# Second half's down projection in three passes of rounded parts and two bursts; the order of the work redrawn

## The chip, the core and the metric

The kernel runs on one core of a Trainium2 chip. The metric is the device time in microseconds (us), lower being better. Engines are named as the profile names them: PE is TensorE (matmuls; PEld its weight loads), DVE is VectorE, ACT is ScalarE, POOL is GpSimd, SP is SyncE, which here only issues DMAs.

## What is computed

A block of a transformer on 1024 tokens of 256 features: layer norm, a linear attention with decay (16 heads of 16), an MLP, and a mixture of experts picked by product keys. The change touches the MLP's last product.

```python
xn = layernorm(x)
attn = deltanet(xn, Wq, Wk, Wv, Wg, bg, Wo, bo)        # scan over tokens, 16 heads
scores, indices = top 8 of 64 pairs out of top 8 x top 8 routing scores
ew = silu(xn . down_embed[indices]) * softmax(scores)
experts = sum_k ew_k * up_embed[indices_k]
mlp = (silu(xn @ gate_w) * (xn @ up_w)) @ down_w       # 256 -> 1024 -> 256
out = x + attn + mlp + experts
```

## The kernel before, in words

**Tiles.** Tokens lie in 8 groups (or chunks) of 128, in two halves of 512. The MLP's inner 1024 channels are 8 tiles of 128, so one half has 8 `gate` and 8 `up` products (gate 0 to 7 and up 0 to 7 are the first half's, 8 to 15 the second's). Each is 128 channels by 512 tokens.

**Two kinds of product.** The big projections split both operands into a rounded high part and a low rest (`HI`, `LO`; type fp32r) and add three products, high by high, high by low, low by high: `product` with its `PASSES` (L706). With 256 inputs (two tiles) a gate, up, `h` (experts' hidden) or `qk` product is 6 matmuls. Others take plain float32 operands, which the profile shows as two matmul records each; among them is the down projection, `down_products` (L887): for a group of 128 tokens, 8 tiles of `mid` against 8 tiles of `down`, 256 columns wide, so 16 records.

**The path of one inner tile u.** PE does gate u and up u; ACT does `silu(u)` into one of two `sil` buffers (L601); DVE's `mlp(u)` multiplies it with the up product into `mid[:, u % 8]` (L1103). After 8 tiles PE does the down products of that half's 4 groups (`d0` to `d3`, then `d4` to `d7`), and DVE's `add_down` adds each to `fin` (L1185). The last product of a group (`o`, L898 and L901: output projection and experts) follows, with `finish` (L1190) and a store.

**Order.** Nothing is scheduled at run time. `ORDER_TEXT` lists the blocks of the main loop by letter: k qk, r queries, t routing, g gate, u up, h hidden, p transposes of the experts' weights, d down, o last. Every engine walks this list and does its part of each block; tables such as `S_AT`, `Y_AT` and `AT` say after which position of the list the attention's pieces (Z denominators, T head transposes, S scores, U state update, Y outputs) and the routing's vector work are put in. Each engine runs its own queue strictly in order, with semaphores between them. `FRONT_TEXT` does the same for the part ahead of it: x are transposes of the normed tokens, k qk, v values. The engines' sequences for the front are written out by hand (`root(0)`, `plain_x(0)`, ... on ACT; `moments(0)`, ... on DVE; `rotate(0)`, ... on POOL).

**Banks.** A block writes into one of PSUM's 8 banks. In the main loop the bank is the one used longest ago out of 0 to 2 (out of 0 to 6 for the first `MANY_BANKS` positions), and PE waits until its former content has been read (`wait_read`). So a gate or up product can be two blocks ahead of ACT and DVE at most.

## Time and profile before

| | |
|---|---|
| median of 3 runs | 180.01 us (179.69 to 180.03) |
| the profiled execution's own time | 179.75 us |
| its span in the trace | 177.8 us |
| PE busy | 165.0 us, 93% |
| DVE busy | 119.7 us, 67% |
| POOL busy, ACT busy | 72.5 us, 68.8 us |

Times in the trace count from the start of the span. The difference of 1.95 us between the execution's time and its span lies around the program and is taken as fixed. A matmul's duration in the trace runs from its start to the modelled end of its drain, so matmuls overlap; what one costs is read from the distance of the starts or from the chain.

### The profile page before, as it was taken

How to read it: one execution, taken by the hardware profiler on the slowest of the kernel's cores; microseconds unless marked ns; L12 is line 12 of the kernel's file. 1: busy time of each engine (PE TensorE's matmuls, PEld its weight loads, DVE VectorE, ACT ScalarE, POOL GpSimd, SP SyncE). 2: the span in 40 equal slices, each digit the busy share in tenths (PEclk: the TensorE clock that was granted, in tenths of full speed). 3: DMA queues.
4: the chain of work that ended last, by engine and by line, in shares of the span. 5: the costliest groups of instructions: out<-in, count | busy, mean ns of one | idle time of the engine just before them, and what ended most of it. 6: DMA issues, size and time to landing. Idle time of an engine off the chain costs nothing.

```text
span 177.8 us, 4833 instructions
## 1 busy us (share of the span) xinstructions
PE 165.0 (93%) x1934; PEld 133.8 (75%) x1934; DVE 119.7 (67%) x321; ACT 68.8 (39%) x147; POOL 72.5 (41%) x89
## 2 busy tenths in 40 slices
PE   0496999999799999999999999999999999999993
PEld 0245898888567877798887878888778889888982
DVE  0689968999999999989536576837378261234210
ACT  3249998448654269001291321068213200400100
POOL 6013940099335682299500860193155159000000
PEclk9999999999999999999999999999999999999999
DMA  5999700001003002020012000010200010000101
GB/s 180 316 392 422 315 6 2 0 0 29 0 0 92 6 4 90 4 88 4 0 33 59 4 6 0 0 33 0 82 10 4 0 63 0 0 4 0 63 0 59
DMA packets 4786, 10.54 MB, mean 59 GB/s; under 512 B 567, under 2 KB 1870, under 8 KB 4638
## 3 DMA queue, kind: packets, MB, share of 16 engines
q1 hardware_dynamic: 4478, 9.86, 15.3%
q0 software_dynamic: 144, 0.33, 0.8%
q8 instruction: 15, 0.25, 0.5%
q10 hardware_dynamic: 144, 0.07, 0.2%
q14 instruction: 5, 0.04, 0.1%
HBM read 9.19 MB, written 1.06 MB: 58 GB/s over the span
## 4 chain that ended last, share of the span: by engine, by line
PE 71%; DVE 15%; ACT 7%; issue 3%; DMA 2%; ACTq 0%; DVEq 0%
PE bank L706 27%; PE bank L887 16%; PE bank L901 8%; PE bank L898 4%; PE bank L869 4%; PE bank L826 3%; PE bank L861 2%; PE bank L878 2%; PE bank L805 2%; DMA work<-x 2%; DVE tops L1028 2%; DVE up_p L329 2%; PE bank L844 2%; PE bank L795 2%; DVE stats L951 2%
## 5 line engine op out<-in xcount | busy, mean ns | idle before, releaser
L887 PE MATMUL bank<-down,mid 128*128 128x256 f32 x128 | 29.0, 382 | 0.0
L887 PEld LDWEIGHTS bank<-down,mid 128*128 128x128 f32 x128 | 24.8, 197 | 2.5
L706 PE MATMUL bank<-xnT,up_p 128*128 128x512 f32 x96 | 25.4, 403 | 0.4 <-DVE mid L1103 0.4
L706 PE MATMUL bank<-xnT,gate_p 128*128 128x512 f32 x96 | 25.1, 398 | 0.6 <-DVE mid L1103 0.6
L706 PEld LDWEIGHTS bank<-xnT,gate_p 128*128 128x128 f32 x96 | 17.6, 188 | 4.4 <-issue 1.0
L706 PEld LDWEIGHTS bank<-xnT,up_p 128*128 128x128 f32 x96 | 17.4, 189 | 4.4 <-issue 1.0
L422 POOL TENSOR_TENSOR qz<-phi,zt 128x256 f32<-128x256 f32 x8 | 7.3, 906 | 30.5 <-DVE zt L1114 30.5
L601 ACT ACTIVATE sil<-bank 128x512 f32<-128x512 f32 x16 | 9.6, 597 | 21.7 <-PE bank L706 21.5
L706 PE MATMUL bank<-early_p,xnT 128*128 128x272 f32 (+1 forms) x84 | 15.9, 339 | 0.5 <-DVE early_p L339 0.5
L408 POOL TENSOR_TENSOR ropeA<-ropeA,phi 128x256 f32<-128x256 f32 x16 | 13.3, 854 | 7.3 <-DVE phi L986 7.3
L901 PE MATMUL bank<-ue,coef 128*128 128x256 f32 x64 | 15.1, 379 | 0.0
L706 PEld LDWEIGHTS bank<-early_p,xnT 128*128 128x128 f32 x84 | 12.7, 188 | 2.2 <-DVE early_p L339 0.7
L1144 DVE TENSOR_TENSOR early<-bank,cst 128x256 f32<-128x256 f32 x32 | 11.8, 415 | 3.7 <-PE bank L826 3.6
L1103 DVE TENSOR_TENSOR mid<-sil,bank 128x512 f32<-128x512 f32 x16 | 10.8, 672 | 4.6 <-issue 2.2
L622 ACT ACTIVATE yT<-bank 128x128 f32<-128x128 f32 x16 | 3.6, 283 | 25.7 <-PE bank L869 25.7
L901 PEld LDWEIGHTS bank<-ue,coef 128*128 128x128 f32 x64 | 12.2, 191 | 1.6
L706 PE MATMUL bank<-xnT,deT 128*128 128x512 f32 x48 | 12.8, 408 | 0.0
L1190 DVE TENSOR_TENSOR phi<-bank,phi 128x256 f32<-128x256 f32 x8 | 3.4, 420 | 13.0 <-PE bank L901 13.0
L1185 DVE TENSOR_TENSOR phi<-bank,phi 128x256 f32<-128x256 f32 x8 | 3.4, 423 | 12.6 <-PE bank L887 12.6
L472 POOL TENSOR_TENSOR prob<-prob,yw 128x512 f32<-128x512 f32 x8 | 11.1, 1393 | 1.8 <-DVE prob L1093 1.8
L429 POOL TENSOR_TENSOR phi<-phi,qscale 128x256 f32<-128x256 f32 x8 | 5.0, 620 | 16.1 <-DVE qscale L1133 16.1
L992 DVE SCALAR_TENSOR_TENSOR phi<-ropeA,phi 128x512 f32<-128x512 f32 x8 | 6.9, 869 | 6.4 <-ACT ropeA L595 6.4
(145 smaller groups left out, 307.2 us busy)
## 6 DMA issues: line engine op xcount, KB each, us to landing
work<-x SPq DMA_DIRECT2D x4, 256.0 KB, 5.5
prob<-w_gu SPq DMA_DIRECT2D x2, 512.0 KB, 10.2
mid<-w_gu SPq DMA_DIRECT2D x2, 512.0 KB, 11.1
down<-w_down SPq DMA_DIRECT2D x1, 1024.0 KB, 13.4
phi<-x SPq DMA_DIRECT2D x4, 256.0 KB, 3.6
out<-phi SPq DMA_DIRECT2D x4, 256.0 KB, 2.7
carry<-carried SPq DMA_DIRECT2D x7, 128.0 KB, 3.2
early<-w_vr SPq DMA_DIRECT2D x1, 528.0 KB, 8.2
```

Source lines behind the costliest of these rows:

```text
L408: g.tensor_tensor(a[:, :, s, :], a[:, :, s, :], b[:, :, 1 - s, :], ALU.add).then_inc(S["rot_ready"], 1)
L422: g.tensor_tensor(qz[:], phi[:, c, 0:HID], zt[:, c % 2], ALU.mult).then_inc(S["qz_ready"], 1)
L472: g.tensor_tensor(prob[:, b], prob[:, b], yw[:, q].unsqueeze(1).broadcast_to([P, NXI, NKEY]), ALU.mult).then_inc(S["prob1_ready"], 1)
L601: a.activation(sil[:, u % 2], place("gate", u)[:], ACT.Silu).then_inc(S["silu_ready"], 1)
L706: mm = t_.matmul(out_, lhs(a), rhs(b), start=i == 0, stop=i == n - 1)
L869: mm = t_.matmul(output_at[s][TILE * tile:TILE * tile + TILE, u * SUB:(u + 1) * SUB], vpad[own, c, 4 * u + tile, o * D:o * D + TILE], sc[o ...
L887: mm = t_.matmul(place("down", g)[:, 0:HID], mid[:, m, group_cols(g, HT)], down[:, m, :], start=m == 0, stop=m == MC - 1)
L898: t_.matmul(o, yT[:, k, group_cols(g, HT)], wo[:, k, :], start=k == 0, stop=False)
L901: mm = t_.matmul(o, coef[:, g % 2, e, :], ue[:, e, :], start=False, stop=e == EC - 1)
L992: v.scalar_tensor_tensor(phi[:, t, :], ropeA[:, t % ROPES], 1.0, phi[:, t], ALU.min, ALU.add).then_inc(S["phi_ready"], 1)
L1103: v.tensor_tensor(mid[:, u % MC, :], sil[:, u % 2], place("up", u)[:], ALU.mult).then_inc(S["mlp_ready"], 1)
L1144: v.tensor_tensor(sc[:, c % 2, tile, :].rearrange("p (i n) -> p i n", n=SUB), score_bank[tile][:, 0:2 * P].rearrange("p (i n) -> p i n", n ...
```

## The change

The diff has three parts.

First, the second half's down projection (d4 to d7) goes from plain float32 to `product`, in three passes of fp32r parts, and each group of tokens is done in two bursts of four inner tiles: `a4` to `a7` (kind `part`) take tiles 0 to 3 once up 11 is through, `d4` to `d7` take tiles 4 to 7 once up 15 is. For that `mlp(u)` for u of 8 and more only multiplies in place into `sil`; ACT's `mid_hi(u)` writes the rounded part into `mid_r`, DVE's `mid_lo(u)` the rest. `down_hi` (4 ACT copies into columns of `xnT` that nobody reads any longer) and `down_lo` (4 DVE subtractions, in place of `down`) split the weights, once. A part's result is added to `fin` by `add_part`, so each group of the second half has two additions. The first half's down products stay as they were.

```diff
+            def mid_hi(u):
+                act.wait_ge(S["prod_ready"], u - MC + 1)
+                if u < MC + 4:
+                    act.wait_ge(S["d_done"], GPH)
+                else:
+                    act.wait_ge(S["d_done"], 2 * GPH)
+                a.activation(mid_part(u, HI), sil[:, u % 2], ACT.Copy).then_inc(S["mid_hi"], 1)
...
+                for j in range(4):
+                    a.activation(xnT[:, j // 2, j % 2, 0:2 * HID], down[:, 2 * j:2 * j + 2, :].rearrange("p m n -> p (m n)"), ACT.Copy).then_inc(S["down_split"], 1)
...
+            def part_products(g, first):
+
+                what = "part" if first else "down"
+                wait_place_free(pe, what, g)
+                pe.wait_ge(S["mlp_ready"], MC + 4 if first else 2 * MC)
+                pe.wait_ge(S["down_split"], 5)
+                own = range(0, 4) if first else range(4, MC)
+                mm = product(place(what, g)[:, 0:HID], [(lambda a, m=m: mid_part(m, a)[:, group_cols(g, HT)], lambda b, m=m: down_w(m, b)) for m in own])
+                mm.then_inc(S["d_done"], 1)
...
                 if u >= MC:
-                    dve.wait_ge(S["d_done"], GPH)
-                elif u >= 4:
+                    v.tensor_tensor(sil[:, u % 2], sil[:, u % 2], place("up", u)[:], ALU.mult).then_inc(S["prod_ready"], 1)
+                    return
+                if u >= 4:
...
+            def mid_lo(u):
+                dve.wait_ge(S["mid_hi"], u - MC + 1)
+                v.tensor_tensor(mid_part(u, LO), sil[:, u % 2], mid_part(u, HI).bitcast(F32), ALU.subtract).then_inc(S["mlp_ready"], 1)
```

Second, the main loop's list and nearly all its tables are new, among them `MANY_BANKS` (2 becomes 14) and the lags at which `mid_hi` and `mid_lo` follow an up product (1 and 2 positions).

```diff
-ORDER_TEXT = """r0 r1 t0 g0 t1 k3 u0 g1 u1 h0 h1 g2 u2 u3 g3 u4 g4 g5 h2 g6 k4 k5 h3 u5 u6 g7 u7 k6 d0 d1 d2 g8 d3 u8 g9 g10 p0
-u9 u10 p1 g11 o0 g12 k7 u11 p2 u12 p3 o1 g13 h4 h5 g14 u13 g15 u14 o2 u15 h6 h7 o3 p4 d4 d5 p5 o4 d6 p6 o5 p7 d7 o6 o7"""
+ORDER_TEXT = """k3 r0 r1 t0 t1 u0 g0 g1 u1 g2 u2 g3 u3 h0 h1 g4 h2 g5 g6 u4 k4 u5 k5 g7 u6 u7 k6 h3 d0 d1 d2 p0 d3 g8 g9 u8 u9 g10 u10
+g11 p1 u11 g12 o0 a4 g13 a5 a6 o1 p2 a7 p3 k7 u12 u13 g14 h4 g15 u14 u15 h5 h6 d4 h7 o2 d5 o3 p4 d6 p5 o4 p6 d7 o5 p7 o6 o7"""
...
-MANY_BANKS = 2
+MANY_BANKS = 14
```

Third, the front is in another order: k0 and k1 no longer stand together, the split of the v and query weights (`vr_lo`) moves from DVE to POOL, two of the eight normalisations (3 and 5) from DVE to ACT, DVE takes the second block's moments ahead of the first block's scale, POOL splits the first gate weights between `rotate(0)` and `rotate(1)`, and the loads of x 1, headrows and down are issued earlier.

```diff
-FRONT_TEXT = "x0 x1 k0 k1 x2 x3 v0 v1 x4 x5 x6 k2 x7 v2 v3 v4 v5 v6 v7"
+FRONT_TEXT = "x0 x1 k0 x2 k1 x3 x4 x5 v0 k2 v1 x6 x7 v2 v3 v4 v5 v6 v7"
...
             weights_hi()
+            vr_lo(pool, g)
             rotate(0)
+            split_weights(pool, g, 0)
             rotate(1)
-            split_weights(pool, g, 0)
             rotate(2)
```

**Where rows move, place one: POOL's front.** Before, POOL's queue ahead of the main loop reads as follows; L401 rounds the v weights, L408 are the rotations (two instructions each), L329 the split of gate weights, L415 the first key scale.

```order
L401 CAST early_p<-early 128x800
L408 ISA
L408 TENSOR_TENSOR ropeA<-ropeA,phi 128x32x8 x4
L329 TENSOR_TENSOR gate_p<-prob,gate_p 128x2x512
L408 TENSOR_TENSOR ropeA<-ropeA,phi 128x32x8 x2
L415 TENSOR_TENSOR phi<-phi,rdec 128x256
```

In the changed kernel (L366 is `vr_lo`, L435 the rotations, L356 the gate weights' split) it reads:

```order
L428 CAST early_p<-early 128x800
L366 ISA
L366 TENSOR_TENSOR early_p<-early,early_p 128x800
L435 TENSOR_TENSOR ropeA<-ropeA,phi 128x32x8 x2
L356 TENSOR_TENSOR gate_p<-prob,gate_p 128x2x512
L435 TENSOR_TENSOR ropeA<-ropeA,phi 128x32x8 x4
```

The split of the gate weights now stands ahead of the second rotation, and the v weights' split ahead of the first.

**Place two: DVE at the start of the second half.** Before, around up 9, up 10 and up 11 (L1103 is `mlp`, L1144 the score masks, L1179 the experts' coefficients, L1093 the experts' mask):

```order
L1179 TENSOR_TENSOR coef<-bank,work 128x512
L1093 TENSOR_TENSOR prob<-yrank,xcount 128x512
L1103 TENSOR_TENSOR mid<-sil,bank 128x512 x2
L1144 TENSOR_TENSOR early<-bank,cst 128x256 x4
L1179 TENSOR_TENSOR coef<-bank,work 128x512
L1093 TENSOR_TENSOR prob<-yrank,xcount 128x512
```

In the changed kernel, from the product of up 8 (L1168) on; L1176 is `mid_lo`, L1183 `down_lo`, L1225 the masks, L1161 the experts' mask, L1260 the coefficients:

```order
L1168 TENSOR_TENSOR sil<-sil,bank 128x512
L1225 TENSOR_TENSOR early<-bank,cst 128x256 x2
L1168 TENSOR_TENSOR sil<-sil,bank 128x512
L1176 TENSOR_TENSOR mid_r<-sil,mid_r 128x512
L1183 TENSOR_TENSOR down_r<-down,xnT 128x512 x4
L1161 TENSOR_TENSOR prob<-yrank,xcount 128x512
L1168 TENSOR_TENSOR sil<-sil,bank 128x512
L1176 TENSOR_TENSOR mid_r<-sil,mid_r 128x512
L1225 TENSOR_TENSOR early<-bank,cst 128x256 x2
L1176 TENSOR_TENSOR mid_r<-sil,mid_r 128x512
L1260 TENSOR_TENSOR coef<-bank,work 128x512
```

The multiplications of the second half are each followed by a subtraction two positions later, and the four weight subtractions stand behind the first of them.

**Place three: PE ahead of the last burst.** Before, from up 15's predecessor to d4 and d5 (L706 split products, L795 Z, L826 scores, L878 p, L887 down, L898 and L901 the last product):

```order
L706 MATMUL bank<-xnT,up_p 128x512 x6
L706 MATMUL bank<-xnT,deT 128x512 x12
L795 MATMUL bank<-phi,cst 128x256
L898 MATMUL bank<-wo,yT 128x256 x2
L901 MATMUL bank<-ue,coef 128x256 x4
L826 MATMUL bank<-ring 64x128 x16
L878 MATMUL bank<-cst,prob 128x128 x4
L887 MATMUL bank<-down,mid 128x256 x16
```

In the changed kernel, from up 14 and up 15 to the beginning of d4 (L759 split products, L858 T, L848 Z):

```order
L759 MATMUL bank<-xnT,up_p 128x512 x12
L759 MATMUL bank<-xnT,deT 128x512 x6
L858 MATMUL bank<-cst,phi 128x128 x4
L759 MATMUL bank<-xnT,deT 128x512 x6
L848 MATMUL bank<-phi,cst 128x256
L759 MATMUL bank<-xnT,mid_r 128x256
L759 MATMUL bank<-down_r,mid_r 128x256
L759 MATMUL bank<-xnT,mid_r 128x256 x2
```

Between up 15 and the first down product of the half there now stand two `h` products, T and Z; before there were also an `o` block, the scores and p4.

## Rows read from the trace of the kernel before

**Rows 1.** The page's first row: busy time, share of the span, instructions of each engine

```profile
PE 165.0 (93%) x1934; PEld 133.8 (75%) x1934; DVE 119.7 (67%) x321; ACT 68.8 (39%) x147; POOL 72.5 (41%) x89
```

**Rows 2.** By stage: busy us (count) of PE, PEld, DVE, ACT, POOL; clock, DMA

```profile
6.30:14.50 8.20, 7.09 (x17) 3.42 (x17) 6.81 (x22) 3.71 (x8) 0.85 (x1) 1.00 1.03 374
14.50:28.20 13.70, 12.64 (x81) 11.03 (x82) 11.86 (x21) 13.36 (x37) 8.04 (x7) 1.00 0.52 206
28.20:48.60 20.40, 19.41 (x93) 15.56 (x92) 19.70 (x99) 12.80 (x20) 10.10 (x11) 1.00 0.02 6
48.60:74.60 26.00, 25.70 (x457) 19.72 (x457) 25.25 (x55) 13.07 (x28) 12.96 (x16) 1.00 0.11 34
74.60:175.00 100.40, 100.13 (x1290) 84.03 (x1290) 53.94 (x121) 24.10 (x52) 37.54 (x44) 1.00 0.06 20
```

**Rows 3.** The chain that ended last: start, length, what

```profile
28.30 0.21 DVE yrank L998
...
47.79 0.69 DVE mid L1103
...
48.61 1.61 PE bank L706 x6
...
74.59 7.11 PE bank L887 x32
...
106.26 0.86 PE bank L898 x4
107.12 1.73 PE bank L901 x8
...
113.89 1.38 PE bank L706 x6
...
121.52 0.44 PE bank L805 x4
...
144.84 6.91 PE bank L887 x32
```

**Rows 4.** PE's waits: us in total, times, longest

```profile
PE bank L714 <- ACT xn L553: 1.1, 1, 1.1
PE bank L706 <- DVE mid L1103: 1.0, 2, 0.6
```

**Rows 5.** PE in order of time: start, us to the last modelled end, what

```profile
8.01 5.56 PE L748 MATMUL bank<-early,phi 128*128 128x512 f32 x8 [0.61 <-DVE phi L969]
...
19.86 4.76 PE L706 MATMUL bank<-early_p,xnT 128*128 128x272 f32 x36
24.45 2.94 PE L706 MATMUL bank<-xnT,early_p 128*128 128x512 f32 x12
```

**Rows 6.** Groups by form: busy us, mean ns, idle time before and its releaser

```profile
L887 PEld LDWEIGHTS bank<-down,mid 128*128 128x128 f32 x128 | 24.8, 197 | 2.5
L706 PEld LDWEIGHTS bank<-early_p,xnT 128*128 128x128 f32 x84 | 12.7, 188 | 2.2 <-DVE early_p L339 0.7
L1103 DVE TENSOR_TENSOR mid<-sil,bank 128x512 f32<-128x512 f32 x16 | 10.8, 672 | 4.6 <-issue 2.2 <-PE bank L706 1.6 <-ACT sil L601 0.8
L1144 DVE TENSOR_TENSOR early<-bank,cst 128x256 f32<-128x256 f32 x32 | 11.8, 415 | 3.7 <-PE bank L826 3.6
L601 ACT ACTIVATE sil<-bank 128x512 f32<-128x512 f32 x16 | 9.6, 597 | 21.7 <-PE bank L706 21.5
L339 DVE TENSOR_TENSOR early_p<-early,early_p 128x800 fp32r<-128x800 f32 x1 | 1.0, 957 | 0.0
```

**Rows 7.** POOL in order of time, the front

```profile
16.01 3.01 POOL L408 TENSOR_TENSOR ropeA<-ropeA,phi 128x256 f32<-128x256 f32 x4 [3.87 <-DVE phi L986]
19.19 3.19 POOL L329 TENSOR_TENSOR gate_p<-prob,gate_p 128x1024 fp32r<-128x1024 f32 x1 [0.17 <-ACT gate_p L585]
```

**Rows 8.** ACT in order of time, the front's end

```profile
21.82 0.72 ACT L594 ACTIVATE phi<-ropeA 128x512 f32<-128x512 f32 x1
...
26.15 0.56 ACT L579 ACTIVATE vpad<-bank 128x256 f32<-128x256 f32 x1
```

More of the change, by code:

```diff
@@ L90, in before, with adds @@
     return sum(at < n or same and at == n for at in places)
+def adds(g):
+    return g + 1 if g < GPH else g + 1 + GPH
 def ahead(c):
@@ L121, in sb, with shared @@
             return ctx.enter_context(nc.sbuf_tensor(name, shape, dt))
+        def shared(name, shape):
+            with nc.sbuf_tensor(name, shape, F32) as t:
+                return t
         def sem(name):
@@ L135, in build @@
         yT = sb("yT", [P, HG, HT])
-        mid = sb("mid", [P, MC, HT])
+        mid = shared("mid", [P, MC, HT])
+        mid_r = sb("mid_r", [P, MC, HT], F32R)
         ring = sb("ring", [P, 2, 2 * HG * P + 2 * HG * P])
@@ L187, in stage, with mid_part, down_w @@
             return (prob2[:, w] if w < 2 else mid2[:, w - 2]).rearrange("p (k n) -> p k n", k=KC)
+        def mid_part(u, part):
+            return mid_r[:, 2 * (u % 4) + part, :]
+        def down_w(m, part):
+            if part == LO:
+                return down_r[:, m, :]
+            return xnT[:, m // 4, m // 2 % 2, m % 2 * HID:m % 2 * HID + HID]
         sil = sb("sil", [P, 2, HT])
@@ L294, in wait_read @@
             elif kind == "up":
-                eng.wait_ge(S["mlp_ready"], j + 1)
+                if j < MC:
+                    eng.wait_ge(S["mlp_ready"], j + 1)
+                else:
+                    eng.wait_ge(S["prod_ready"], j - MC + 1)
+            elif kind == "part":
+                eng.wait_ge(S["fa_ready"], j + 1)
             elif kind == "h":
@@ L675, in _ @@
                     features(ORDER[n - LAG["feat"]][1])
+                if n >= LAG["hi"] and ORDER[n - LAG["hi"]][0] == "up" and ORDER[n - LAG["hi"]][1] >= MC:
+                    mid_hi(ORDER[n - LAG["hi"]][1])
+                if n == AT["down_hi"]:
+                    down_hi()
                 if kind == "gate":
@@ L924, in _ @@
                     prob_transposes(i)
+                elif kind == "part":
+                    part_products(i, True)
                 elif kind == "down":
-                    down_products(i)
+                    if i < GPH:
+                        down_products(i)
+                    else:
+                        part_products(i, False)
                 else:
@@ L1099, in mlp, with down_lo @@
                 if u >= MC:
-                    dve.wait_ge(S["d_done"], GPH)
-                elif u >= 4:
+                    v.tensor_tensor(sil[:, u % 2], sil[:, u % 2], place("up", u)[:], ALU.mult).then_inc(S["prod_ready"], 1)
+                    return
+                if u >= 4:
                     dve.wait_ge(S[f"gu{2 + (u - 4) // 2}_lo"], 1)
                 v.tensor_tensor(mid[:, u % MC, :], sil[:, u % 2], place("up", u)[:], ALU.mult).then_inc(S["mlp_ready"], 1)
+            def mid_lo(u):
+                dve.wait_ge(S["mid_hi"], u - MC + 1)
+                v.tensor_tensor(mid_part(u, LO), sil[:, u % 2], mid_part(u, HI).bitcast(F32), ALU.subtract).then_inc(S["mlp_ready"], 1)
+            def down_lo():
+                dve.wait_ge(S["d_done"], GPH)
+                dve.wait_ge(S["down_split"], 4)
+                for j in range(4):
+                    own = slice(2 * j, 2 * j + 2)
+                    op = v.tensor_tensor(down_r[:, own, :].rearrange("p m n -> p (m n)"), down[:, own, :].rearrange("p m n -> p (m n)"), xnT[:, j // 2, j % 2, 0:2 * HID].bitcast(F32), ALU.subtract)
+                op.then_inc(S["down_split"], 1)
             def key_sums(c):
@@ L1271, in _ @@
                     mlp(i)
+                if n >= LAG["lo"] and ORDER[n - LAG["lo"]][0] == "up" and ORDER[n - LAG["lo"]][1] >= MC:
+                    mid_lo(ORDER[n - LAG["lo"]][1])
+                if n == AT["down_lo"]:
+                    down_lo()
                 if kind == "qk":
@@ L1277, in _ @@
                     coef_product(i)
+                if kind == "part":
+                    add_part(i)
                 if kind == "down":
```

107 lines of the change are left out of this document (61 added, 46 removed).

## The prediction, made before the changed kernel ran

> **What bounds the kernel now.** I read the page's first row [rows 1], then the busy time by stage [rows 2], then the chain [rows 3]. PE is busy 93% of the span, and the stages say where the rest is: from 74.6 us to the end PE is busy 100.13 of 100.40 us, while DVE works 53.94 of them. In this stretch the time is the sum of PE's work, nothing else. From 48.6 to 74.6 us PE is at 25.70 and DVE at 25.25 of 26.0: both full, so a wait in either is felt. From 28.2 to 48.6 us DVE is at 19.70 of 20.40, and the chain lies on DVE there (its first piece shown is the decay's bias at 28.30, its last `mlp(3)` at 47.79); it passes to PE at 48.61 and stays there to the end [rows 3]. Before 28.2 us PE idles 1.11 us from its first matmul to 14.5 us and 1.06 us after that, and ACT is full (13.36 of 13.70) [rows 2]. PE's waits with a cause are small: 1.1 us on a normalised tile by ACT, 1.0 us on `mlp` in the main loop [rows 4].
>
> So what shortens a PE block after 74.6 us comes off the end one to one; what moves in the front counts only through what DVE hands on at about 28 us.
>
> **Part one, the three passes on PE.** Removed: for each of d4 to d7, 16 records at 6.91/32 = 0.216 us (the piece at 144.84 us) [rows 3], 3.46 us a group. Added: for each group two bursts of 4 tiles by 3 passes, 24 fp32r matmuls of 256 columns. The trace has this kind at two other widths. At 272 columns 36 of them start from 19.86 to 24.45: 4.59/36 = 0.1275 us. At 512 columns a block of 6 takes 1.38 us (the piece at 113.89), 0.230 us each [rows 3]. A straight line through the two gives 0.120 us at 256 columns; the 272-column value itself is the upper bound, and half of the 512-column value, 0.116, the lower one. I take 0.121, as 256 is nearly 272. A group then costs 24 x 0.121 = 2.90 us, 0.56 less than before; four groups give **-2.2 us** (bounds -1.6 and -2.7). That each group now ends two accumulations, not one, I charge with 0.02 us four times: -2.1.
>
> At this place a rule of the Trainium skill is worth weighing. The row shows pairs of load and matmul every 0.1275 us although a load alone lasts 188 ns on average [rows 5, 6]: the load for the next matmul lies under the present one. The Trainium skill, TensorE: Matmul & The Clock Gate, Part 3 (The mechanism), says that a weight load overlaps a running matmul only when it goes to another row group, and all loads here are of full height. By that rule a pair would be the sum of both. By the row it is not, since 0.1275 is less than the load's own duration.
>
> **Part two, what feeds the bursts.** The trace has no `mid_hi`, `mid_lo` or `down_lo`; the nearest rows are the silu of the same size, 597 ns, and the multiplication of the same size, 672 ns [rows 6]. Added on DVE: 8 `mid_lo`, 4 subtractions of `down_lo` and 4 more additions of 256 columns, 0.42 each by the mask of that width [rows 6]: 12 x 0.67 + 1.7 = 9.7 us. Added on ACT: 8 `mid_hi` and 4 of `down_hi`, 12 x 0.6 = 7.2 us. After 74.6 us DVE has 46 us free and ACT 76 [rows 2], so the amount is covered; the question is delay.
>
> *First burst.* a4 needs `mid_lo(11)`. Between up 11 and a4, PE has gate 12 (1.39) and o0 (0.86 + 1.73 = 2.59), 3.98 us [rows 3]. The path up 11, product, `mid_hi`, `mid_lo` is 0.67 + 0.60 + 0.67 = 1.94 us, and DVE has a pair of masks (twice 0.42) in between: 2.8 us. It fits with about 1 us to spare. Behind `mid_lo(11)` stand DVE's `finish(0)` and the additions of the parts, which nobody needs at once. The 2.7 us of `down_lo` stand ahead of the product of up 10, and up 11 needs that bank. From the end of up 8 on DVE has two products, the subtraction for 8, `down_lo` and the product of up 10: with its wait for up 9, 1.39 + 0.67 + 0.67 + 2.7 + 0.67 = 6.1 us. PE meanwhile does up 9, g10, Y3, up 10, T4, g11, S4, U4 and p1: four blocks of 1.39 alone are 5.6 us, and the attention's pieces bring it to about 9. Hidden.
>
> *Second burst.* d4 needs `mid_lo(15)`. Behind up 15 PE has h5, T6 (0.44), h6 and Z7 (about the same): 3.65 us [rows 3]. The path is again 1.94, with an experts' mask (about 0.7) in DVE's queue ahead of it: 2.6 us. It fits with 1 us. Both `sil` buffers are held longer (until `mid_lo`, two positions on), so silu(14) waits for `mid_lo(12)`; the bank of g14 is asked for by up 14, after h4, g15, Y5 and U5, over 4 us later. Cost 0, bounds 0 and +2.
>
> **Part three, front and early loop.** Taken off DVE: the split of 800 columns (0.96) and two normalisations of 256 columns (0.42 each by the mask's row) [rows 6]. But DVE is then short of input, not of time: what it hands on at 28 us depends on ACT's last v copy, at 26.15 before [rows 8]. On ACT the second feature step waits for `rotate(1)`, which POOL now does behind the gate split. Before, both rotations ran from 16.01 to 19.02, and the split took 3.19 [rows 7]. Now the first rotation ends near 17.5, the split near 20.7, the second rotation near 22.2; ACT's second feature step, at 21.82 before, thus starts at 22.2, and the last `xnT_hi` now stands behind it instead of ahead. ACT also has two normalisations more (half a microsecond each, estimated from the silu's 0.6 for twice the columns and a fixed part). I make ACT's last v copy 27.9 at its end, against about 26.5, so the decay's bias starts near 27.9 against 28.2. It no longer stands behind DVE's 1.2 us split of up weights, which is where the lost time comes back. Moments 1 ahead of scale 0 delays PE's first matmul by 0.6 us; the wait is spent before ACT is full.
>
> From there DVE has the same list as before up to `mlp(3)`, except that the indices, the count and the first query weights (2.6 us) now come after it and feature 3 (0.7) before: `mlp(3)` ends at about 46.5, and PE reaches g4 then, with up 4 (1.39) not yet done, which it was at 48.61 before. That is ahead by 0.7 us. But silu(6), which frees the bank of up 5, waits for `mlp(4)`, and that now stands behind the pair sums, about 2.5 us of DVE work; I find up 5 delayed by about 0.5. Sum at d0: 0, bounds -1.5 and +3. The seven banks for 14 positions let PE run ahead of DVE, yet DVE is full, so they only shift who waits.
>
> **The sum.** On the profiled execution: 179.75 - 2.1 + 0 + 0 = 177.65. The median of the runs is 0.26 higher than it, so **177.9 us**, 1.2% less.
>
> **Rivals.**
> *The early loop gains too (0.16).* PE's idle time after its first matmul and ahead of 74.6 us is 1.11 + 1.06 + 0.99 + 0.30 = 3.5 us [rows 2], and k0 and k1 took 5.56 us to the last drain [rows 5], where eight passes of 512 columns at twice the down products' 0.216 take 3.5. If the new order wins 1.8 of this: 176.1. For it speaks that DVE loses 1.8 us of work; against, that ACT, full there, gains 1.
> *The bursts wait (0.16).* The slack is only about 1 us at a4 and d4, by queues added up. If another DVE piece slips between, each burst waits 0.7 or so: 179.3.
> *The front is late (0.13), and the change ends slower.* One mechanism: POOL's split of 800 columns. DVE takes 0.96 us for it; POOL took 3.19 us for 1024 columns [rows 7], so 2.5 us here, ahead of the first rotation. With POOL's rotations, ACT's second feature step, the last `xnT_hi` and the v copies strung behind it, a delay of the decay's bias beyond 2.1 us eats the gain; at 5 us it is 181.0. Against it: POOL sat idle for 3.87 us ahead of its first rotation [rows 7], and 2.5 fits in there.
> *Three passes cost as much (0.06).* At 0.144 us a matmul, the gain is nil: 180.0. The 0.1275 at 272 columns speaks against it, a token stride of 2 in the loaded `mid` for it, though the loads of the same stride in the old down products show 197 ns against 188.
> *Loads are not hidden (0.01).* Then a pair is 0.12 + 0.19 us, a group 7.4, four groups +16 us: 195.7. This is what the rule quoted above would do; the 0.1275 us row excludes it nearly.
>
> **How the numbers follow.** The forecast has 0.48, its own range being 177.0 to 178.9 (the bounds of the pass price, and half a microsecond of early shift). Changes of up to 0.2% (0.36 us) can hardly be told from none. Faster: 0.47 of the forecast, 0.16, half of the waiting bursts 0.08, 0.01, sum 0.72. Same: 0.01 + 0.04 + 0.01 + 0.04 = 0.10. Slower: 0.04 + 0.12 + 0.01 + 0.01 = 0.18. The range of eight in ten leaves out the better half of the first rival (below 175.9) and the worse half of the late front (above 180.9).
>
> **What would show it.** Right: matmuls of the bursts start 0.12 us apart, a burst taking 1.45; PE busy 2.1 less; d0 starts at 74.6 or within a microsecond of it; no wait of a burst on `mid_r` over 0.3 us; the chain on PE from about 47 us to the end. Wrong: starts 0.14 apart or more; the decay's bias on DVE later than 29; a wait on `mid_r` or `sil` in PE's list of over 1 us; DVE in the chain after 75 us.

## The result and the profile after

The changed kernel is slower: **181.23 us** as the median of 16 runs (180.02 to 182.43), against 179.65 us for the kernel before (16 runs, 179.15 to 180.33), a ratio of 1.0084 with an interval of 1.0064 to 1.0103. The forecast was 177.9 us. The profiled execution took 180.29 us (span 178.5), so it lies at the fast end of its own runs, while that of before (179.75) lies in the middle of them.

The page's first row, to be held against [rows 1]:

```profile
PE 163.6 (92%) x1966; PEld 132.1 (74%) x1966; DVE 128.9 (72%) x334; ACT 79.1 (44%) x163; POOL 77.7 (44%) x90
```

PE has 1.4 us less to do and DVE 9.2, ACT 10.3 us more. The stages, cut at the same events as [rows 2] (decay's bias on DVE, g4 on PE, d0, and here up 15 as well):

```profile
27.20:47.15 19.95, 19.38 (x96) 15.94 (x95) 17.48 (x92) 16.57 (x25) 8.59 (x10) 1.00 0.03 8
47.15:76.50 29.35, 27.74 (x432) 20.49 (x432) 26.45 (x59) 12.54 (x28) 14.27 (x15) 1.00 0.10 29
76.60:131.20 54.60, 54.13 (x753) 45.66 (x753) 42.44 (x88) 17.60 (x37) 30.01 (x33) 1.00 0.07 19
131.20:140.70 9.50, 9.40 (x161) 7.29 (x161) 7.54 (x18) 6.31 (x9) 5.70 (x7) 1.00 0.13 43
140.70:175.60 34.90, 34.89 (x442) 30.17 (x442) 14.93 (x35) 7.16 (x20) 5.03 (x7) 1.00 0.05 17
```

The first d0 matmul starts at 76.5 us, against 74.5 before; from there to the end PE is full as before. PE's idle time between the bias and d0 went from 1.3 us (0.99 + 0.30) to 2.2 (0.57 + 1.61), and PE also has more to do in between, 47.1 us of work against 45.0. The chain of the work that ended last (start, length, what), its front, the early loop and the second half:

```profile
9.00 0.75 DVE stats L1019 x2
...
16.13 1.42 POOL ropeA L435 x2
17.54 2.37 POOL gate_p L356
19.91 1.44 POOL ropeA L435 x2
21.38 0.64 ACT phi L622
...
36.53 1.03 POOL pair L463
...
40.03 1.28 ACT L629
...
42.46 1.28 ACT L623
...
44.41 1.28 ACT L629
...
46.33 0.70 DVE mid L1172
...
47.17 2.99 PE bank L759 x12
...
76.59 3.66 PE bank L950 x16
...
123.61 1.45 PE bank L759 x12
...
138.67 1.28 ACT L675
139.97 0.61 ACT work L675
...
140.62 3.02 PE bank L759 x12
...
159.44 1.45 PE bank L759 x12
```

Three things are to be seen. The bursts (x12, L759) take 1.45 us each, as forecast. Ahead of g4 the chain, which lay on DVE before [rows 3], crosses POOL and three function table loads of ACT (1.28 us each). And at 138.67 a fourth load stands ahead of an `h` silu on which up 15 waits. Who waits between 47 and 77 us on PE, and between 27 and 77 on DVE (us in total, times, longest):

```profile
PE bank L858 <- POOL phi L456: 0.7, 1, 0.7
PE bank L759 <- DVE mid L1172: 0.6, 1, 0.6
PE bank L848 <- DVE upd L1236: 0.4, 1, 0.4
```

```profile
DVE den L1208 <- POOL qz L449: 1.3, 1, 1.3
DVE zt L1195 <- PE bank L848: 0.7, 1, 0.7
DVE yrank L1079 <- PE bank L814: 0.7, 1, 0.7
DVE phi L1060 <- ACT ropeA L623: 0.6, 1, 0.6
DVE tops L1091 <- ACT route L599: 0.5, 1, 0.5
```

Before, DVE had a single wait of 0.4 us there. Now it is busy 43.9 of 49.3 us, where it was at 44.85 of 46.3 [rows 2].

### The profile page after: what moved, and what is told of

It reads as the page before. It is cut to its first block, busy times and chain, and to the rows that moved or that the text cites. A ratio compares the mean times of both kernels' runs of the same rounds, so it can differ in the third digit from the quotient of the medians.

```text
span 178.5 us, 4949 instructions
## 1 busy us (share of the span) xinstructions
PE 163.6 (92%) x1966; PEld 132.1 (74%) x1966; DVE 128.9 (72%) x334; ACT 79.1 (44%) x163; POOL 77.7 (44%) x90
## 4 chain that ended last, share of the span: by engine, by line
PE 66%; DVE 10%; ACT 8%; POOL 5%; issue 4%; DMA 4%; SPq 1%; DVEq 0%; ACTq 0%; POOLq 0%
PE bank L759 32%; PE bank L950 8%; PE bank L964 8%; PE bank L961 4%; DMA work<-x 4%; PE bank L922 3%; PE bank L879 3%; POOL ropeA L435 2%; PE bank L931 2%; PE bank L914 2%; PE bank L848 2%; PE bank L858 2%; ACT L629 1%; POOL gate_p L356 1%; ACT phi L622 1%
## 5 line engine op out<-in xcount | busy, mean ns | idle before, releaser
L759 PE MATMUL bank<-xnT,up_p 128*128 128x512 f32 x96 | 25.7, 405 | 0.1
L759 PE MATMUL bank<-xnT,gate_p 128*128 128x512 f32 x96 | 25.2, 401 | 0.6 <-DVE mid L1172 0.6
L759 PEld LDWEIGHTS bank<-xnT,gate_p 128*128 128x128 f32 x96 | 17.7, 188 | 4.6 <-issue 1.0
L435 POOL TENSOR_TENSOR ropeA<-ropeA,phi 128x256 f32<-128x256 f32 x16 | 13.4, 862 | 16.5 <-DVE phi L1054 16.5
L759 PEld LDWEIGHTS bank<-xnT,up_p 128*128 128x128 f32 x96 | 17.2, 188 | 4.5 <-ACT work L675 0.5
L759 PE MATMUL bank<-early_p,xnT 128*128 128x272 f32 (+1 forms) x84 | 16.4, 343 | 0.2 <-ACT yrank L609 0.2
L499 POOL TENSOR_TENSOR prob<-prob,yw 128x512 f32<-128x512 f32 x8 | 12.1, 1510 | 6.4 <-DVE prob L1161 6.4
L950 PE MATMUL bank<-down,mid 128*128 128x256 f32 x64 | 14.8, 384 | 0.0
L759 PEld LDWEIGHTS bank<-early_p,xnT 128*128 128x128 f32 x84 | 12.5, 188 | 2.0 <-issue 0.8
L1278 DVE TENSOR_TENSOR phi<-bank,phi 128x256 f32<-128x256 f32 x8 | 3.4, 423 | 14.6 <-PE bank L964 14.6
L1225 DVE TENSOR_TENSOR early<-bank,cst 128x256 f32<-128x256 f32 x32 | 11.8, 411 | 2.8 <-PE bank L879 2.7
L759 PE MATMUL bank<-xnT,mid_r 128*128 128x256 f32 x64 | 13.4, 294 | 0.2 <-issue 0.2
L656 ACT ACTIVATE ring<-bank 128x256 f32<-128x256 f32 x8 | 3.1, 383 | 23.4 <-PE bank L858 23.4
L950 PEld LDWEIGHTS bank<-down,mid 128*128 128x128 f32 x64 | 12.2, 196 | 1.3 <-issue 0.2
L449 POOL TENSOR_TENSOR qz<-phi,zt 128x256 f32<-128x256 f32 x8 | 6.8, 853 | 13.2 <-DVE zt L1195 11.9
L759 PE MATMUL bank<-xnT,deT 128*128 128x512 f32 x48 | 12.2, 392 | 0.0
L767 PE MATMUL bank<-cst,xn 128*128 128x128 f32 x16 | 3.5, 325 | 8.4 <-DVE xn L1285 6.1
L759 PEld LDWEIGHTS bank<-xnT,mid_r 128*128 128x128 f32 x64 | 10.6, 196 | 0.7 <-issue 0.6
```

Of the source, the lines that this page charges most:

```text
L435: g.tensor_tensor(a[:, :, s, :], a[:, :, s, :], b[:, :, 1 - s, :], ALU.add).then_inc(S["rot_ready"], 1)
L449: g.tensor_tensor(qz[:], phi[:, c, 0:HID], zt[:, c % 2], ALU.mult).then_inc(S["qz_ready"], 1)
L499: g.tensor_tensor(prob[:, b], prob[:, b], yw[:, q].unsqueeze(1).broadcast_to([P, NXI, NKEY]), ALU.mult).then_inc(S["prob1_ready"], 1)
L759: mm = t_.matmul(out_, lhs(a), rhs(b), start=i == 0, stop=i == n - 1)
L950: mm = t_.matmul(place("down", g)[:, 0:HID], mid[:, m, group_cols(g, HT)], down[:, m, :], start=m == 0, stop=m == MC - 1)
L1225: v.tensor_tensor(sc[:, c % 2, tile, :].rearrange("p (i n) -> p i n", n=SUB), score_bank[tile][:, 0:2 * P].rearrange("p (i n) -> p i n", n ...
```

## The experiments

All ratios are to the kernel before, run on the same chip beside each. With it stand the start of the decay's bias on DVE and that of d0, from the profiles, and PE's idle time between the two.

| kernel | median us | ratio (interval) | bias | d0 | idle |
|---|---|---|---|---|---|
| before | 179.65 | 1 | 28.2 | 74.5 | 1.3 |
| changed | 181.23 | 1.0084 (1.0064 to 1.0103) | 27.2 | 76.5 | 2.2 |
| changed, again | 181.07 | 1.0072 (1.0042 to 1.0102) | 28.6 | 77.8 | 2.2 |
| new front alone | 180.62 | 1.005 (1.0024 to 1.0076) | 28.2 | 76.0 | 0.95 |
| without new front | 181.63 | 1.0118 (1.0072 to 1.0163) | 28.3 | 78.0 | 4.6 |
| front freed of x | 179.91 | 1.001 (0.9992 to 1.0028) | 26.3 | 75.5 | 2.2 |
| T1's scale first | 180.73 | 1.0084 (1.0057 to 1.0111) | 27.2 | 76.8 | |
| both mended | 180.14 | 1.0032 (1.0007 to 1.0057) | 26.7 | 76.3 | |
| passes in before's list | 187.91 | 1.0426 (1.0394 to 1.0458) | | | |
| the same, parts sooner | 192.52 | 1.0671 (1.0626 to 1.0716) | | | |
| changed list, no passes | 182.18 | 1.0161 (1.0129 to 1.0192) | 27.3 | 76.5 | 2.2 |
| joined | 177.58 | 0.989 (0.9876 to 0.9905) | 28.0 | 74.3 | |
| joined, h4 first | 177.13 | 0.9876 (0.9861 to 0.9891) | 27.8 | 74.2 | |
| joined, new front | 177.54 | 0.9886 (0.9853 to 0.992) | 27.0 | 74.8 | 0.95 |
| joined, many banks | 177.2 | 0.9864 (0.9842 to 0.9886) | 27.9 | 74.2 | 1.3 |
| Z1 sooner | 182.25 | 1.0145 (1.0114 to 1.0177) | 28.0 | 78.4 | |
| new first 15 blocks | 180.18 | 1.004 (1.0021 to 1.0058) | 28.5 | 77.6 | 4.3 |
| new blocks 16 to 28 | 178.9 | 0.9953 (0.9932 to 0.9974) | 28.2 | 75.5 | 2.5 |
| first 15, feature 3 sooner | 180.66 | 1.0073 (1.0051 to 1.0095) | 27.7 | 77.6 | 3.9 |
| changed, feature 3 sooner | 180.28 | 1.0045 (1.0025 to 1.0065) | 28.2 | 77.2 | 2.0 |

**The changed kernel again**, with no edit.

> The changed kernel as it is, for a second trace and as the measure of the three runs beside it. Both theories: about 1.008 of the kernel before. Theory one (the loss is fixed, by waits that the new order makes ahead of d0): d0 starts near 76.5 us in this trace too. Theory two (the loss varies from run to run, by something in the front such as the arrival of the x blocks): PE's first v or k product and the decay's bias start at another time here than in the first trace, by half a microsecond or more.

181.07 us, with runs from 180.03 to 182.26. In its profile the second pair of moments starts at 11.24 us and not at 10.01, since x arrived later, and d0 is 1.3 us later than in the first profile. From the bias to d0 it is 49.3 us in both profiles. So the first profile showed only half a microsecond of the loss because its x came early. That the arrival of x makes the wider spread of the changed kernel is likely and not shown: the kernel freed of x below still spreads over 1.8 us.

**The new front alone**: the kernel before, with `FRONT_TEXT` and the engines' front sequences of the changed one.

```diff
-FRONT_TEXT = "x0 x1 k0 k1 x2 x3 v0 v1 x4 x5 x6 k2 x7 v2 v3 v4 v5 v6 v7"
+FRONT_TEXT = "x0 x1 k0 x2 k1 x3 x4 x5 v0 k2 v1 x6 x7 v2 v3 v4 v5 v6 v7"
...
```

> The kernel before with only the new front (its order, its banks, the engines' hand-written sequences and the order of the loads). Theory one, main loop to blame: ratio 0.995 to 1.003, as DVE gets the decay's bias up to 1 us sooner and PE the same blocks up to 1.5 us later. Theory two, front to blame: ratio 1.006 or more, with the runs spread over 2 us as those of the changed kernel are.

Slower by 0.9 us. In the profiled execution, one of the slowest of its twelve (181.23 us), PE waits 0.86 us on ACT's normalisation, and then runs k1 at half its pace. PE in order of time, from 8 us:

```profile
8.02 3.75 PE L751 MATMUL bank<-early,phi 128*128 128x512 f32 x4 [0.61 <-DVE phi L972]
12.64 0.69 PE L717 MATMUL bank<-cst,xn 128*128 128x128 f32 x2 [0.86 <-ACT xn L554]
13.12 3.62 PE L751 MATMUL bank<-early,phi 128*128 128x512 f32 x4
```

In [rows 5] k0 and k1 stood together and took 5.56 us; here they take 3.75 + 3.62. The slow k1 isn't a mark of the new front: in the changed kernel, and in the joined kernel with the new front, k1 takes 1.88 us. What these profiles share with this one is read behind the bias: d0 comes 47.8 us after it here, 46.3 in the kernel before, and PE is busy for 46.9 us of the stretch instead of 45.0. Some of PE's front work now stands behind the bias.

**The changed kernel without its new front** (the same piece of the diff taken back).

> The changed kernel with the front of the kernel before; main order, seven banks and the three passes stay. Theory one: as slow as the changed kernel, ratio 1.005 to 1.012, with PE waiting on a query scale and on mlp between 47 and 63 us. Theory two: ratio 0.992 to 1.000, runs within 1.2 us of one another.

Slower still. PE idles 4.6 us between bias and d0: 1.7 us ahead of beta's transposition (it now stands third in the list, before fifth, and with the old front DVE's decay isn't ready so soon), 1.2 on a silu, 1.0 on POOL's query scale. So the new early list fits the old front badly.

**Passes in the list of before**: the changed kernel with `ORDER_TEXT`, tables and front of before, `a4` to `a7` put in behind up 12.

```diff
-... u12 p3 o1 g13 ...
+... u12 a4 a5 a6 a7 p3 o1 g13 ...
```

With a4 and a5 behind p2 and a6 and a7 behind p3 the engines' queues wait for one another in a circle, so there is no time for that placing. In the one that ran, two biases of `fin` are also moved ahead, since the parts need them.

> The three passes in two bursts in the list of before: a4 to a7 stand behind u12, two biases of fin are moved ahead (positions of up 9 and p1) since the parts need them, all other tables keep their blocks; front of before. If a pass costs 0.12 us and the bursts are fed in time: 2.1 us less, at most 0.6 given back for a4 standing close behind up 11, ratio 0.988 to 0.992. If the feeding of the bursts is what makes the change slow: 1.000 or more, with waits on mid_r or sil in PE's list.

Much slower, at a place neither theory gave. DVE's queue, then PE's, around a4 (start, length; in brackets the wait ahead and its cause):

```profile
118.03 0.42 DVE L1205 TENSOR_REDUCE den<-qz 128x16 f32<-128x256 f32 x1 [0.61 <-POOL qz L449]
...
119.99 1.12 DVE L1173 TENSOR_TENSOR mid_r<-sil,mid_r 128x512 fp32r<-128x512 f32 x1
```

```profile
121.21 0.56 PE L756 MATMUL bank<-xnT,mid_r 128*128 128x256 f32 x1 [4.07 <-issue]
```

`mid_lo(11)` stands behind 4 us of DVE's queue: the coefficients, the next chunk's denominators and query weights (0.61 us of waiting for POOL among them) and the product of up 12. PE idles 4.07 us and then runs at a lower clock level. This is the rival of the waiting bursts, at nearly six times its price. It shows that the passes do not pay at this place of the old list; other places were not tried.

**The same with both parts one position sooner** for tiles 8 to 11.

```diff
-                if n >= LAG["lo"] and ORDER[n - LAG["lo"]][0] == "up" and ORDER[n - LAG["lo"]][1] >= MC:
-                    mid_lo(ORDER[n - LAG["lo"]][1])
+                for u in range(MC, 2 * MC):
+                    if n == ORDER.index(("up", u)) + LAG["lo"] - (u < MC + 4):
+                        mid_lo(u)
...
```

> The list of before with the bursts put in behind u12, as two runs ago, where PE stood 4 us ahead of a4 because DVE's rest of up 11 was queued behind chunk 5's query weights; here the rounded part and the rest of up 8 to 11 are each taken one position sooner. If that queue was the cause: the 4 us wait goes, ratio 0.992 to 1.005. If another wait for POOL or ACT stands behind it: still 1.02 or more.

My mend made it worse by 4.6 us. The wait ahead of a4 is gone (it starts at 122.42, right behind up 12), and others stand in its place. ACT's `mid_hi` now waits 6.0 us for DVE's product, which stands behind the four subtractions of `down_lo` (4.85 us); ACT's copy into `ring` stands behind `mid_hi`, and PE waits 5.1 us for it ahead of the scores at 108.01. Between the bursts PE waits 0.9, 2.9 and 1.8 us for DVE. The granted clock is 0.50 from 106.7 to 113.3 and from 130.4 to 140.1 us. The only profile is of the slowest of its six executions (194.77), so how much of the 4.6 us each wait makes in the median stays open.

**The front freed of x**, in the changed kernel.

```diff
-            moments(2)
-            scales(1)
+            scales(1)
+            moments(2)
...
-            root(2)
-            normalise(3)
             normalise(2)
+            normalise(3)
+            root(2)
```

> The changed kernel, with DVE taking scale 1 ahead of the moments of x blocks 2 and 3, and ACT normalising groups 2 and 3 ahead of the root that needs x 3. Theory one (the new front puts every normalisation behind the arrival of x 2 and x 3, which comes at 9 us in one execution and at 11 in another): x2's transposes start near 11.3 us, 1 to 2 us less than the changed kernel as median, ratio to before 0.997 to 1.003. Theory two (POOL's queue, gate split ahead of the second rotation, holds ACT's second feature step anyway): at most 0.5 us gained, ratio 1.005 or more, ACT waiting on POOL's rotation.

1.3 us better than the changed kernel; the bias starts at 26.3. (One of the 12 executions took 405.59 us; nothing on record tells why, and the median hardly depends on it.) In the order of the change DVE waits 1.39 us for x in front of work that is ready:

```profile
9.00 0.75 DVE L1019 BATCH_NORM_STATS2 stats<-work 128x6 f32<-128x256 f32 x2 [1.39 <-DMA work<-x]
```

**T1's query scale first**: POOL's count and weighing, and DVE's sums, moved behind it, alone and with the front freed.

```diff
-AT = dict(... sums=19, ... weigh=17, count_x=16, ...)
+AT = dict(... sums=20, ... weigh=18, count_x=18, ...)
```

> The changed kernel, with POOL scaling chunk 1's queries ahead of the expert counts and pair weights (moved to position 18), and DVE multiplying up 4 ahead of the pair sums (moved to 20). Theory one (PE waits for these two between 55 and 63 us): the waits of 0.7 on POOL's scale and 0.4 on the update go, 1.0 to 1.5 us less than the changed kernel, ratio 1.000 to 1.003. Theory two (DVE is full there, so another wait takes their place): 0.3 us or nothing gained.

> Both edits of the two kernels beside it. If both causes are right and add up: 2.5 us less than the changed kernel, ratio 0.994 (0.990 to 0.998). If DVE is the bound up to d0 whatever the front hands on: no better than the better of the two.

Neither gains. The wait on POOL's scale is still 0.6 us, and a wait of 0.8 us of PE on DVE's mask comes up instead.

**The changed list without the passes**: plain float32 products, still in two bursts, `mlp` writing `mid` for all tiles.

```diff
-                mm = product(place(what, g)[:, 0:HID], [(lambda a, m=m: mid_part(m, a)[:, group_cols(g, HT)], lambda b, m=m: down_w(m, b)) for m in own])
+                for m in own:
+                    mm = t_.matmul(place(what, g)[:, 0:HID], mid[:, m, group_cols(g, HT)], down[:, m, :], start=m == own[0], stop=m == own[-1])
```

> The changed kernel, front and order as they are, but with the second half's down products in plain float32 (still in two bursts, nothing split). Theory one (the passes save what the rows say and feeding them costs nothing): 2.1 us slower than the changed kernel, ratio to before 1.019 (1.016 to 1.022). Theory two (DVE's and ACT's added work eats the gain): 1 us or less slower than the changed kernel, ratio 1.013 or less.

182.18 us, profiled span 180.1 against 178.5 at the same bias and d0: the passes with all their feeding gain 1.6 us. That lies between the two theories. The stretches of the two profiles show where the rest is: from d0 to the last `finish` this kernel takes 100.75 us and the changed one 99.10, but the pair of up 14 and up 15 takes 3.03 us here and 3.40 there. So the bursts save 2.0 us, and 0.4 of it is given back at up 15.

**Joined**: front, list and tables of before up to d0, those of the changed kernel from d0 on; and the same with ACT's `features(7)` moved behind the silu of h4.

```diff
                 if kind == "h":
                     expert_silu(i)
+                if ORDER[n - LAG["feat"]] == ("qk", 7):
+                    features(7)
```

> Front, list and tables of before up to d0, list and tables of the changed kernel with the three passes from d0 on (the same 28 blocks stand ahead of d0 in both lists). If the loss lies ahead of d0 and the passes give 2.1 us less 0.35 for the wait of up 15: d0 starts near 74.5 us, 1.8 us less than before, ratio 0.990 (0.987 to 0.993). If the second half's bursts are what costs: 0.998 or more, with d0 at 74.5 all the same.

> The kernel beside it, with ACT's feature step of chunk 7 (two table loads) moved behind the silu of h4 instead of ahead of it. If the 0.35 us before up 15 is ACT's queue: a further 0.3 to 0.5 us, ratio 0.988. If silu 15, now later, takes its place: no change.

1.1% and 1.24% faster than before: the late part of the change does what the prediction said, and all of the loss is made ahead of d0. The second kernel removes what was left at up 15. The intervals of the two overlap, so this rests on the profiles: the pair of up 14 and up 15 is 0.39 us shorter. In the changed kernel ACT, and PE's weight loads, read there in order of time:

```profile
135.60 0.60 ACT L629 ACTIVATE sil<-bank 128x512 f32<-128x512 f32 x1 [1.36 <-DVE mid_r L1176]
...
138.67 1.28 ACT L675 ACT_TABLE_LOAD   x1
139.97 0.60 ACT L675 ACTIVATE work<-bank 128x512 f32<-128x512 f32 x1
```

```profile
140.62 1.23 PEld L759 LDWEIGHTS bank<-xnT,up_p 128*128 128x128 f32 x6 [0.53 <-ACT work L675]
```

ACT's queue is late by two things: silu 14 stood 1.36 us until `mid_lo(12)` had freed its buffer, and feature 7 with its two table loads stands between it and the silu of h4. In the kernel without the passes the same queue stands at the same times, but PE comes 0.9 us later and doesn't wait.

The pair of up 14 and up 15 in the joined kernel, and with h4 first:

```profile
136.13 3.42 PE L756 MATMUL bank<-xnT,up_p 128*128 128x512 f32 x12
```

```profile
136.03 3.03 PE L758 MATMUL bank<-xnT,up_p 128*128 128x512 f32 x12
```

**Joined with the new front** (freed of x), and **with `MANY_BANKS` 14**.

> The fastest kernel so far (front and list of before up to d0, the changed list from there, h4's silu first) with the new front, mended so that no normalisation waits for x 2 or x 3. If the new front hands on the decay's bias 1.5 us sooner and DVE, full up to d0, passes it on: d0 near 73, 1.0 to 1.5 us less, ratio 0.979 to 0.983. If the front's gain on DVE is lost because PE gets through its own front blocks later: no gain or up to 1 us worse, ratio 0.987 to 0.993.

> The fastest kernel so far with seven banks for the first 14 positions instead of 2. If banks were what makes the changed list slow up to d0: slower here too, 0.992 or more. If they only shift who waits while DVE is full: the same within 0.2%, PE's two waits on mlp of 1.0 us in sum gone or moved, d0 still 46.3 us behind the decay's bias.

The front hands on the bias 0.8 us sooner and d0 comes 0.6 later; the time doesn't gain, and its spread grows to 177.04 to 178.98, where the slowest has a mean clock of 0.990 and the others 0.998 or more. The banks do nothing for good or bad.

**Z1 two positions sooner.**

```diff
-Z_AT = (7, 16, 20, 27, 30, 44, 54, 61)
+Z_AT = (7, 14, 20, 27, 30, 44, 54, 61)
```

> The changed kernel with chunk 1's denominators at position 14, where the kernel before has them, instead of 16. DVE stands 0.66 us waiting for them at 50 us. If DVE's waits in the new list are what d0's delay consists of: that wait goes and d0 follows the bias by 48.6 us instead of 49.3, ratio to the changed kernel 0.996. If the next wait takes its place, as when the scale was moved: 49.2 or more, no gain.

Slower: PE now waits 2.4 us on POOL's query scale in place of 0.7, and it does so at T0 and not at T1. Behind the wait, from 52.8 to 56.2 us, the granted clock is 0.50. PE's waits, and the clock in 40 slices of the span in tenths of full speed:

```profile
PE bank L858 <- POOL phi L456: 2.4, 1, 2.4
PEclk9999999999987999999999999999999999999999
```

From T0 over g5, S0 and U0 to the start of g6 PE takes 4.4 us, against 3.3 in the changed kernel at 1.00. That 1.1 us is as much as the whole loss against the changed kernel (1.1 us in the ratios, 1.1 at d0 counted from the bias), and all six executions have a mean clock of 0.989 to 0.991, where 15 of 16 of the changed kernel have 0.998 or more. So what is slower here is the clock, and the edit itself neither gains nor loses by this reckoning.

**The early list divided** at block 15, where both lists have done the same blocks; base is the joined kernel with h4 first and many banks (0.9864).

```diff
-r0 r1 t0 g0 t1 k3 u0 g1 u1 h0 h1 g2 u2 u3 g3
+k3 r0 r1 t0 t1 u0 g0 g1 u1 g2 u2 g3 u3 h0 h1
```

```diff
-u4 g4 g5 h2 g6 k4 k5 h3 u5 u6 g7 u7 k6
+g4 h2 g5 g6 u4 k4 u5 k5 g7 u6 u7 k6 h3
```

> The best kernel so far (front and early list of before, changed list from d0 on, ScalarE's h4 silu sooner, 14 many-bank positions; 177.2 us, d0 46.3 us behind the decay's bias), but the first 15 blocks of the list (up to the fourth gate, fourth up, h0 and h1) and what stands in them in the changed kernel's order; the 13 after that as before. The new list ahead of d0 costs 3 us as a whole. Theory one (the loss begins in the first 15 blocks: there two table loads more on ScalarE, 2.6 us, and the window's work sooner than DVE can use it): d0 47.8 us or more behind the bias, 178.7 us or more. Theory two (the loss is made behind them, where indices, count and query weights meet POOL's and PE's work): within 0.5 us of 46.3, 177.2 to 177.8.

> The other half of the same division: the first 15 blocks as before, blocks 16 to 28 (up to d0) and what stands in them in the changed kernel's order. Theory one (loss in the first 15): d0 within 0.7 us of 46.3 behind the bias, 177.2 to 177.9 us. Theory two (loss behind them): 2 us or more later, 179.2 us or more. If both halves lose, the two losses should add up to about 3 us; if neither does, the loss needs both together.

Both halves lose: the first costs 1.0040 - 0.9864 = 0.0176, 3.2 us, the second 0.0089, 1.6 us. Together they cost, beside the old front, 1.0118 - 0.989 = 0.0228, 4.1 us, so they nearly add. In the profiles d0 comes 49.1 and 47.3 us behind the bias, 2.8 and 1.0 more than in the base. PE's wait in the first half is the one of the kernel without the new front:

```profile
PE bank L813 <- issue: 1.6, 1, 1.6
PE bank L857 <- POOL phi L456: 1.3, 1, 1.3
PE bank L758 <- ACT sil L628: 1.1, 1, 1.1
```

and in the second half it is again T1 that waits for POOL's scale, with d0 1.0 us later:

```profile
PE bank L857 <- POOL phi L456: 1.3, 1, 1.3
PE bank L758 <- DVE mid L1171: 0.9, 2, 0.5
```

**Two table loads less**: `features(3)` on ACT right behind the window's exponentials, in the changed kernel and in the half.

```diff
                     a.activation(yw[:], yw[:], ACT.Exp).then_inc(S["yw_exp"], 1)
+                    features(3)
```

> The changed kernel with one move on ScalarE: the relu and exp of the fourth qk tile (feature 3) stand right behind the exponentials of the window, under the same function table, and not behind the third silu. Theory one (the chain of the changed kernel between 39.4 and 46.3 us lies on ScalarE's table loads, three of 1.28 us, two of which exist only because feature 3 stands between two silus): the two loads are gone, the third and fourth silu of that stretch come 1.1 us later and 2.6 us sooner, DVE's wait of 0.64 us on that exp goes and mlp(3) starts at about 45.6 in place of 46.33; d0 follows the decay's bias by 48.6 us or less in place of 49.3, time about 180.5, 0.997 of the changed kernel. Theory two (the waits are spread, another takes the place as in the two kernels before): 49.1 to 49.4, and 181.0 to 181.3.

> The kernel with the changed first 15 blocks alone, and feature 3 on ScalarE right behind the window's exponentials, so without the two table loads. Theory one (the loads are the loss of this part): back to within 0.5 us of the kernel with the list of before, d0 46.8 us or less behind the bias, 177.2 to 177.7 us. Theory two: no different from the kernel with the changed first 15 blocks.

ACT is busy 2.5 us less (76.6), and the changed kernel comes to 1.0045. But `mlp(3)` follows the bias by 18.8 us, after 19.1 in the changed kernel, and d0 by 49.0 after 49.3: theory one wanted 0.7 us there. By the medians the gain is 0.7 us (1.0084 - 1.0045), with intervals that just touch, so the loads cost between 0.3 and 0.7 us in the changed kernel, the smaller part of the early list's loss.

The half can't be read by its medians (1.0073 after 1.004), since its clock falls:

```profile
PEclk9999999999996999999999999999999999999999
```

PE waits 1.9 us on POOL's scale, where it waited 1.3 without the edit, and then the granted clock is 0.50 from 53.6 to 57.0 us. From T0 over g5, S0, U0 and h2 to the start of g6 takes 5.8 us instead of 4.8. Eight of nine executions have a mean clock of 0.990 or 0.991, against one of ten without the edit. Without this microsecond the edit would gain about 0.2 us at d0, still far from what theory one asks. That the loads stand in the chain and yet are worth little would follow if its other strands, POOL's and DVE's, are about as long; this is argued and not shown.

## Why the prediction was wrong, step by step

**The step that failed is "Sum at d0: 0" of part three.** The joined kernel prices the late part at -0.011, so beside the new front the early list costs 1.0084 - 1.005 + 0.011 = 0.0144, 2.6 us, and beside the old one 4.1; the new front alone costs 0.9. It was to be 0 for both together, with +3 as the bound. Three premises under it fell.

*"From there DVE has the same list as before."* It has 44 us of work in 49, and waits for 4.7 of the rest, on POOL, ACT and PE. The working added DVE's durations as if its inputs were there; a DVE that was full could be counted so, one that gets a new order cannot, as the change gives each other engine a new order too.

*Time handed on at the bias.* The bias did start at 27.2 (27.9 forecast), and a microsecond sooner than before, though at 28.6 in the second profile. It gained nothing: beside the old list the new front brings d0 47.8 us behind the bias, not 46.3, since PE has its own work to finish first. Of the 3.0 us by which d0 moved away from the bias in the changed kernel, 1.5 are this, and 1.5 are the list (1.9, as U2 no longer stands ahead of d0).

*PE ahead of d0.* At g4 the forecast was 46.5, it was 47.17, though PE had idled only 0.57 us by then. From 47 to 76.5 it idled 1.61 us, 0.30 before [rows 2]: T1 on POOL's query scale, Z2 on DVE, g4 on `mlp(3)`. Moving single pieces to take such waits away didn't gain (T1's scale first, alone and with the front freed; Z1 sooner, where the lower clock hides what the edit did); the division shows a loss on both sides of block 15. The share of each reordered piece stays open.

**Part two: cost 0 in the feeding, bound +2.** The first burst was fed but for a wait of 0.24 us, so the microsecond to spare wasn't there; the second burst didn't wait. Missed was ACT's queue at up 15: silu 14, held by `mid_lo(12)`, and feature 7, with a table load ahead of its exp and one behind, stood in front of h4's silu. The price is 0.37 to 0.39 us, by the kernels without the passes and with h4 first. Also mis-sized was `mid_lo`: 0.67 us forecast, and 0.68 alone, but 1.12 to 1.48 for the four of eight that stand beside a POOL operation (at 105.61, 108.39, 134.39 and 136.09).

**Part one came out as forecast.** A burst of 12 takes 1.45 us, 0.121 each. From d0 to the last `finish` the changed kernel takes 99.0 us (76.59 to 175.63), before 100.4; and U2 (0.41) now stands behind d0. That is 1.8, and with up 15's wait 2.15 us, for the 2.1 forecast; the kernel without the passes gives 2.0 for the bursts alone and 1.6 with the wait. The bursts settle the weighed point too: load and matmul come every 0.120 us. The rule of the Trainium skill, TensorE: Matmul & The Clock Gate, Part 3 (The mechanism), that a weight load overlaps a running matmul only for another row group, does not hold for them.

**The rivals.** The late front came true in its sign, not in its mechanism. POOL's 800 columns took 1.88 us, for 2.5 feared, and were done 1.4 us before the first rotation at 16.13. What came late was x: DVE and ACT now ask for the second and third block ahead of work that needed neither, 1.3 us by the freed front. The early loop didn't gain. The waiting bursts are real in the list of before (4.07 us), and absent in the new one. The range, 175.9 to 180.9, ended 0.3 us below the median. Its upper end is the bound of +3 at d0 with everything else as forecast; in the second profile d0 comes 3.3 us later than before, and up 15's wait comes on top.

The joined kernel with h4 first, **177.13 us**, is the best of all: the passes, the late list, and nothing new ahead of d0. It is 0.8 us below the forecast.

## What to carry over

A change that has a costed part and a reordered part should be priced apart, and the reordered part given a range of both signs however well the queues were added up: a sum along one full engine holds only while all the others keep their order. Before believing time "handed on sooner", look whether the next engine was waiting for it. And the first thing to build is the half of the change whose price stands in the trace, here everything from d0 on.
